# Who copies the turned keys: ScalarE for tiles 4 to 6, VectorE for tile 7, in the preparation of a two-layer transformer kernel

## The diff under test

ScalarE gets a new step that copies the turned keys of tiles 4, 5 and 6 and counts on a semaphore of its own; VectorE keeps tiles 0 to 3 and 7. ScalarE moves the last tile's projection (`move_qkv(7)`) and makes its high part (`qk_high(7)`) ahead of the first weight sum, where these stood behind it. The waits of TensorE follow the new counts.

```diff
@@ turn_qk (TensorE)
-                    if ready is kT_ready and u > QTILES:
+                    if ready is kT_ready and u > QTILES + 2:
+                        e.wait_ge(kT_late_moved, u - 5)
+                    elif ready is kT_ready and u > QTILES:
                         e.wait_ge(moved, u - 1)
@@ slot (TensorE)
                 if n == 0:
-                    e.wait_ge(kT_moved, NK)
+                    e.wait_ge(kT_late_moved, NK // 2 - 1)
+                    e.wait_ge(kT_moved, NK // 2 + 1)
@@ ScalarE
+            def move_late_k(u):
+                e.wait_ge(kT_ready, u + 1)
+                act.copy(KT[0:TW, :, u * P:(u + 1) * P],
+                         bank16(key_bank(u))[0:TW, 0:4 * P].rearrange("p (h s) -> p h s", h=4)).then_inc(kT_late_moved, 1)
@@ ScalarE, order
             move_qkv(6)
             qk_high(6)
+            move_qkv(7)
+            move_late_k(4)
+            qk_high(7)
+            move_late_k(5)
             weight_sum(0)
-            move_qkv(7)
-            qk_high(7)
+            move_late_k(6)
             for n in range(1, 4):
                 weight_sum(n)
@@ VectorE, order
             move_k(3)
             first_half_max(0)
             rope0(7)
-            move_k(4)
-            first_half_max(1)
-            move_k(5)
-            first_half_max(2)
-            move_k(6)
-            first_half_max(3)
+            for n in range(1, 4):
+                first_half_max(n)
             move_k(7)
             first_half_max(4)
```

More of the change, by code:

```diff
@@ L273, in build @@
         kT_moved = sem("kT_moved")
+        kT_late_moved = sem("kT_late_moved")
         half_ready = sem("half_ready")
```

## The computation

```python
x = x + _L0_attn_ref(_layernorm(x), Wq, Wk, Wv, Wo)
# in it: 16 heads of 16, 4 key heads, rotary embedding on q and k
    q = _apply_rope(q, position_ids)
    k = _apply_rope(k, position_ids)
    scores = jnp.einsum('bshd,bthd->bhst', q, k) * scale
    attn = jax.nn.softmax(scores, axis=-1)
    out = jnp.einsum('bhst,bthd->bshd', attn, v)
    return out @ Wo
# then: a feed-forward block whose weights are rounded to -1, 0, 1 by the mean of their sizes
    gamma = jnp.mean(jnp.abs(w))
    return jnp.clip(jnp.round(w / (gamma + EPS)), -1.0, 1.0)
```

## Where the time went without the edit

| what | us |
|---|---|
| median of 3 runs (lowest, highest) | 188.62 (188.37, 188.76) |
| the profiled execution's own time | 188.47 |
| span of its slowest core | 186.7 |
| spans of all cores | 186.0 to 186.7 |
| PE busy | 175.1 (94%) |
| DVE busy | 146.4 (78%) |
| POOL busy | 113.3 (61%) |
| ACT busy | 106.6 (57%) |

### One profiled run, no edit

The page is one execution under the profiler, slowest core; times in us unless marked ns, Lnnn a source line. Parts: engine busy times, 40 slices in busy tenths (PEclk is TensorE's granted clock), DMA queues, the critical chain, the costliest instruction groups (busy, mean ns, idle before and its releaser), DMA issues.

```text
span 186.7 us, 4536 instructions; the slowest of 8 cores (186.0 to 186.7 us)
## 1 busy us (share of the span) xinstructions
PE 175.1 (94%) x1697; PEld 106.0 (57%) x1697; DVE 146.4 (78%) x305; ACT 106.6 (57%) x258; POOL 113.3 (61%) x129
## 2 busy tenths in 40 slices
PE   7989888999999998999999999999999999999793
PEld 2447642444544444445555555566546778798582
DVE  6679969987887877469789799558999969971663
ACT  2056765479898769877664832441506564555340
POOL 6468420089999999980543529898469856471100
PEclk9999999999999999999999999999999999999999
DMA  5659999998100000000000000222100121000001
GB/s 157 179 200 263 245 418 273 302 281 291 30 0 0 5 0 4 0 0 4 0 4 0 5 0 0 39 37 42 18 0 4 28 49 26 0 0 4 0 0 56
DMA packets 13684, 13.83 MB, mean 74 GB/s; under 512 B 5632, under 2 KB 12000, under 8 KB 13408
## 3 DMA queue, kind: packets, MB, share of 16 engines
q1 hardware_dynamic: 12960, 13.03, 24.3%
q10 hardware_dynamic: 704, 0.52, 1.2%
HBM read 12.24 MB, written 0.26 MB: 67 GB/s over the span
## 4 chain that ended last, share of the span: by engine, by line
PE 37%; POOL 26%; DVE 17%; issue 4%; ACT 1%; POOLq 0%; DVEq 0%
PE psum L828 9%; POOL work L1984 7%; POOL t L1982 7%; POOL t L1986 5%; PE psum L944 5%; PE psum L795 3%; PE psum L763 3%; PE psum L913 3%; DVE mneg L1560 3%; PE psum L931 3%; PE psum L750 2%; PE psum L882 2%; DVE mneg L1636 2%; POOL area L1991 2%; PE psum L704 2%
## 5 line engine op out<-in xcount | busy, mean ns | idle before, releaser
L1316 ACT ACTIVATE area<-psum 128x320 f32<-128x320 f32 (+1 forms) x96 | 42.2, 496 | 9.9 <-PE psum L750 8.5
L1636 DVE TENSOR_REDUCE mneg<-psum 128x1 f16<-128x1024 f32 x31 | 37.1, 1221 | 9.5 <-PE psum L704 9.4
L750 PE MATMUL psum<-area 128*128 128x320 f16 (+1 forms) x96 | 27.7, 330 | 0.7 <-ACT area L1316 0.4
L763 PE MATMUL psum<-area 128*32 128x160 f32 (+1 forms) x512 | 22.3, 292 | 0.1
L704 PE MATMUL psum<-area 128*128 128x512 f16 x62 | 18.5, 381 | 0.2 <-DVE mneg L1560 0.2
L1982 POOL TENSOR_SCALAR t<-area,thr 128x1408 f16<-128x1408 f32 (+2 forms) x4 | 12.2, 3038 | 10.2 <-DVE thr L1571 10.1
L763 PEld LDWEIGHTS psum<-area 128*32 128x32 f32 x512 | 12.7, 109 | 9.2 <-issue 5.9
L750 PEld LDWEIGHTS psum<-area 128*128 128x128 f16 x96 | 9.0, 97 | 15.6 <-ACT area L1316 8.2
L1999 POOL TENSOR_TENSOR area<-area 128x512 f32<-128x512 f32 (+1 forms) x11 | 14.0, 1271 | 5.4 <-DVE area L1693 4.2
L944 PE MATMUL psum<-wo_s,area 128*128 128x256 f32 x64 | 15.2, 382 | 0.0
L631 PE MATMUL psum<-warm 128*128 128x512 f16 x37 | 12.6, 476 | 1.1 <-POOL warm L1946 1.1
(11 more groups left out here) (158 smaller groups left out, 417.0 us busy)
## 6 DMA issues: line engine op xcount, KB each, us to landing
wq_s<-wq SPq DMA_DIRECT2D x1, 2048.0 KB, 11.4
area<-f1w SPq DMA_DIRECT2D x2, 1024.0 KB, 18.2
wo_s<-wo SPq DMA_DIRECT2D x1, 2048.0 KB, 23.1
area<-w SPq DMA_DIRECT2D x2, 704.0 KB, 5.6
area<-x_in SPq DMA_DIRECT2D x4, 256.0 KB, 7.0
area<-vals SPq DMA_DIRECT2D x32, 32.0 KB, 1.9
area<-w SPq DMA_DIRECT2D x1, 640.0 KB, 8.2
wk_s<-wk SPq DMA_DIRECT2D x1, 512.0 KB, 7.1
```

Of the source, the lines that this page charges most:

```text
L750: MM(bank(score_bank(step, part))[:, 0:heads * group_size(step)], KT[:, j, kt * P:(kt + 1) * P], q, start=True, stop=True).then_inc(st_rea ...
L763: last = MM(psum[QD * h:QD * h + QD, 7, 0:n], V0[:, kt, GJ[r][1], :], prob0[:, step % PR, h * n:(h + 1) * n], start=(kt == 0), stop=(kt == ...
L1316: act.activation(prob0[:, step % PR, part * n:(part + 1) * n], bank(score_bank(step, part))[:, 0:n], ACT.Exp, scale=float(D0) ** -0.5).the ...
L1636: dve.tensor_reduce(mneg[:, which:which + 1], psum[:, b:b + 2, :], AX.XY, ALU.max, negate=True).then_inc(max_done, 1)
```

## Timing with the edit

New time over old: 0.9939, so faster.

| | before | after |
|---|---|---|
| median, same session | 188.69 us | 187.30 us (187.26 to 187.68, 6 runs) |
| ratio of the times | 1 | 0.9939 (95% interval 0.9921 to 0.9957) |
| spans of the eight cores in the profiled execution | 186.0 to 186.7 us | 184.2 to 185.4 us |

The kernel became faster by 0.6%: a ratio of 0.9939 on 188.7 us is a gain of 1.15 us, with an interval of 0.8 to 1.5 us. (The median of before includes one disturbed run of 191.42 us, which the ratio leaves out.)

The account below looks back on a forecast made before the run. VectorE's chain of waits at 26 to 33 us bounds it. Copies 0.99 plus rotation 0.4, at most 1.4 us, shrink to about 0.95, less 0.1 to 0.15 us: 188.62 - 0.82 = 187.8 us, range 187.4 to 188.4.

Parts of the forecast that it names:

- The copies, 3 x 0.33 = 0.99 us: VectorE's chain between 26 and 33 us: three copies of turned keys leave it, saving 0.99 us.
- The earlier rotation, 0.4 us: VectorE's rotation of tile 7 starts when the first maximum ends, about 25.95 us instead of 26.39 us: another 0.4 us.
- Not the full 1.4 us, since TensorE's order and the copy of tile 6 would set the pace: Last maxima: TensorE's order and ScalarE's delayed copy leave about 0.95 us of at most 1.4 us.
- ScalarE's copy at 0.58 us: ScalarE's copies of turned keys: estimated 0.58 us each, between 0.37 us for 256 and 1.00 us for 1024 columns.
- The copy of tile 6 done at 29.3 us, the second half products' first maximum at 29.7 us instead of 30.68 us: ScalarE's copy, behind the first weight sum, holds the second half products; their first maximum gains about 0.95 us.
- 0.1 to 0.15 us taken off for reshuffled waits behind it: Behind the last maxima, to the kernel's end: 0.1 to 0.15 us of the gain lost to reshuffled waits.
- The total, 187.8 us: Whole kernel: 188.62 - 0.82 = 187.8 us; chance 0.77 of being faster by over 0.2%.
- The way to the other side, the copy of tile 6 a weight sum late: ScalarE's copy 1.4 us late holds the second half products: loss about 0.45 us, 189.1 us; chance of slower 0.08.

## Afterwards

### Why the prediction was right

Before the change VectorE was the chain between 26 and 33 us: eight half-row maxima at 0.60 us and four copies of turned keys at 0.33 us, behind a rotation of tile 7 that had waited 0.34 us for tile 7's move out of psum, which stood behind ScalarE's first weight sum. Everything later hangs on the end of that row, since the weight thresholds, and so GpSimd's quantisation, follow it. **The main cause of the gain is that three copies left this chain, and next to it that the rotation of tile 7 no longer waits behind the weight sum.** It shows in the stretch from the first half-row maximum to GpSimd's first weight step: 12.58 us before, 11.66 us after, within 0.02 us on all cores. The measured gain of 1.15 us holds more than these 0.92 us; the last point but one says what is known of the rest.

- *The copies, 3 x 0.33 = 0.99 us.* Right. With the copies moved alone, ScalarE's order left as it was, the stretch took 11.79 us on the median core, 0.79 us less than before (188.01 against 188.61 us). The missing 0.20 us agree with what was expected of that variant, that TensorE's order takes back about 0.2 us; this part was not tested by itself.
- *The earlier rotation, 0.4 us.* Right. With ScalarE's order changed alone, the stretch took 12.14 us, 0.44 us less (187.94 against 188.61 us), and VectorE was the chain with all its copies on it.
- *Not the full 1.4 us, since TensorE's order and the copy of tile 6 would set the pace.* Right, and the amount was right: 0.95 us forecast, 0.92 us found. Of the missing 0.50 us, 0.17 us were the copy of tile 6's turned keys, which ScalarE makes after the weight sum (with it ahead of the sum: 11.49 us), and 0.33 us came back when three pairs of filler products, whose result nothing reads, were also left out on TensorE (11.16 us). With both removed, the gain against before is 12.58 - 11.16 = 1.42 us, and the forecast's "1.4 us at most" was the sum of durations in the rows of before.
- *ScalarE's copy at 0.58 us.* Right: 0.57 to 0.58 us. The Trainium skill gives, for an ACTIVATE with immediate scale and bias, 186 ns + 0.833 ns for each element of a partition, and an overlap of about 93 ns between neighbours, in "ScalarE: Activation LUTs", section "What ACT_TABLE_LOAD costs". By that, 512 elements are an estimate of 0.61 us; a single COPY from psum is about 6% shorter here; two back to back, in the variant with the copies moved alone, took 1.05 us together, 0.10 us less than two single ones, so the overlap agrees.
- *The copy of tile 6 done at 29.3 us, the second half products' first maximum at 29.7 us instead of 30.68 us.* Right. The trace has 28.77 and 29.25 us, but on a core on which everything ahead was 0.42 us earlier; with that added, 29.2 and 29.7 us.
- *0.1 to 0.15 us taken off for reshuffled waits behind it.* This term was too large. From the first weight step to the end the cores took 148.74 us before and 148.64 us after: nothing was lost. On core 2 the chain from that step to the end has 262 pieces in both kernels, all but a few the same, and each stands earlier by 1.34 to 1.39 us.
- *The total, 187.8 us.* Forecast was a gain of 0.82 us; the ratio gives 1.15 us (0.8 to 1.5) and the medians 187.30 us, just under the low end of 187.4 us that I gave (the ratio on the 188.62 us of before is 187.47 us). What the trace assigns to the change is 0.92 us; forecast and mechanism are 0.10 us apart, about the term of the reshuffled waits. That the median lies below the range is the rest, which the forecast had no part in. In the profiled execution the mean span was shorter by another 0.27 us ahead of the change, where both kernels have the same instructions: TensorE's 20 filler products at the start took 6.73 us in place of 6.94 us (means of 8 cores), because their pace doubles at a different moment. All six executions of the kernel after are shorter than those of before by more than 0.92 us in the mean span of their cores (1.19 us on average, means of 184.96 to 185.07 us), so this isn't the luck of one execution; the variants with only the copies moved and with the three pairs of fillers left out don't have it. Why this kernel starts faster stays open.
- *The way to the other side, the copy of tile 6 a weight sum late.* It didn't come about: one weight sum of 1.38 us stood ahead of the copy, as worked out, and it cost 0.17 us.

### What to carry to other kernels

When a chain runs on one engine, add up what is taken from it (here 1.42 us), and then write down when each neighbour would be ready: the difference (here 0.50 us) belongs to whoever is next, and two parts that bring 0.44 and 0.79 us alone need not bring their sum. Filler products on TensorE are free only as long as TensorE waits for others; once the other engine is sped up, they are on the chain (0.33 us here). A producer that a faster engine needs should not stand behind a long step whose result is wanted much later, above all not behind one that waits for a load: on one core that wait lengthened the stretch from 11.79 to 12.23 us.

### What the runs showed that I had not expected

- The start of the first half-row maximum differs by up to 1.5 us between cores and executions (23.97 to 25.44 us in the six profiled kernels) with the same work ahead of it, while the stretch behind it repeats within 0.02 us on nearly all cores. To judge a change of half a per cent, a stretch that starts behind the start-up says more than the span.
- Much of that difference comes from TensorE's first 20 filler products, whose series took 5.77 to 7.46 us on the 48 cores of the six profiled executions. They follow each other at 0.43 us and then at 0.21 us, while the profile's granted clock reads 1.00 at both paces (core 0 before, 1.1 to 6.6 and 6.6 to 8.2 us). On the cores where the projections follow right behind that series, its length moves all that comes after.
- Leaving six of TensorE's filler products out lost nothing behind them: granted clock 0.998 to 1.000, last stretch unchanged at 148.6 us.
